# A fused graph kernel whose cosine stage normalises x2 on VectorE, where the scales are made, in place of ScalarE

## The chip, the cores and the metric

The kernel runs on one core of a Trainium2 chip. The metric is the device time of one execution, in microseconds (us). The core has five engines with instruction streams of their own, which meet only through semaphores: PE (TensorE, matmuls), DVE (VectorE), ACT (ScalarE), POOL (GpSimd; here it only issues indirect gathers and scatters) and SP (SyncE; here it only issues plain DMA transfers).

## What is computed

Four graph layers follow one another, each with a residual and a layer norm. x has 100,000 rows of 64 numbers, and there are 50,000 edges, sorted by `dst`:

```python
x = _layernorm(x + L0(x, ...))   # two SAGE convolutions, mean over neighbours
x = _layernorm(x + L1(x, ...))   # cosine similarity of projected rows weighs the edges
x = _layernorm(x + L2(x, ...))   # attention with four heads
x = _layernorm(x + L3(x, ...))   # mean of neighbours, one linear map
def _layernorm(x, axis=-1, eps=1e-05):
    m = jnp.mean(x, axis=axis, keepdims=True)
    v = jnp.var(x, axis=axis, keepdims=True)
    return (x - m) / jnp.sqrt(v + eps)
```

The change lies in the second of these norms, the one behind L1. What it makes is called x2 in the kernel.

## The kernel before

The program is a row of stages, each a block of five engine programs with a barrier between two stages. The stage of this case is `cosine_phase` (L1820); the stage behind it is `heads_phase`, for L2.

**Tiling.** The edges stand in 128 lanes of 392 columns, with one row of 64 numbers at each place. The stage takes the columns in NCH = 14 chunks of G = 28, so a chunk is a tile of 128 x 28 x 64 = 128 x 1792 float32. For a chunk POOL gathers 28 times a column of `x1t` and 28 times a column of `x1a` into `rows` (three buffers). PE turns and projects the rows in T = 7 steps, with ACT copying each step out of PSUM, first to `turned_rows`, then to `proj`. Then DVE computes in `messages(c)`: bias, products, norms, a running sum along the 28 columns (`chain`, L2013), and z, which it writes back into `rows`. Then come the norm's statistics and `var` (L2025, L491 to L495). SP stores z and x2 of the chunk.

**The norm of a chunk** crosses the two engines. ACT takes the root of `var` (L1954). DVE makes `scale` (L2032, L2034) and `shift` (L2037, in `scales`). ACT then makes x2 = z * scale + shift column by column, 28 instructions of 128 x 64 (L1960), each with its column of `scale` and `shift` as per-lane scalars, and raises `x2_ready`. POOL may gather into a buffer of `rows` only when x2 of the chunk that held it is made; the store of x2 is issued by SP after the store of the next chunk's z.

**The tail.** Between a chunk's norm and its successor's projections all engines do a share of another piece of work, `RowsThird` (tiles named `tl_`, L742 to L911): 78 tiles of plain rows, 28 of 128 lanes x 14 rows ("slot tiles") and then 50 of 125 lanes x 16 rows ("node tiles"). It is cut into 81 events, 5 or 6 for each chunk. In event e, ACT copies the turned rows of tile e (L843), takes a root (L848) of what DVE has just made for tile e-2 (L891 to L895), writes 28 columns (slot tile: L866, L869) or 16 columns (node tile: L869) of tile e-3, and takes the root for tile e-1 (L856). DVE runs at the head of each event L882 to L884 for tile e-3 and L891 to L895 for tile e-2, and then the sums and statistics for tile e-1 (L904, L908). SP loads a tile (L796) and stores finished ones (L806, L807; for node tiles L809). The finished rows stand in two buffers, so ACT's L869 for a tile waits until the store of the tile before the last one has landed.

**What sets the order** is the order of the code on each engine. On ACT, a chunk c begins with the norm of chunk c-1 (root, 28 columns), and then come the tail's events, the copies of the projections, and the lengths. On DVE, it begins with `scales(c-1)`, and then come the tail's events and `messages(c)`. Behind the last chunk stand its norm and that of one fix-up row per lane, and POOL's scatter of that row into x2 (L1901) after all stores of x2.

Of the kernel before, what the change touches and what calls it, by code (L numbers as in the profile page):

```python
# [5 lines left out]
ALU = mybir.AluOpType  # L6
# [55 lines left out]
def need(engine, sem, value):  # L62

    if value > 0:
        engine.wait_ge(sem, value)
# [1754 lines left out]
def cosine_phase(nc, m, node_tiles):  # L1820
# [6 lines left out]
    with Phase(nc, "cosine_") as ctx:  # L1827
# [108 lines left out]
        @block.scalar  # L1936
        def _(act):
            def lengths(c):
                act.wait_ge(biased, c + 1)
                need(act, sq_read, c)  # L1940
                act.activation(sq[:, :, :], proj[:, 0, :, :], ACT.Square).then_inc(squared, 1)
                act.wait_ge(sq_read, c + 1)
                act.activation(nrm[:, :, :], nrm[:, :, :], ACT.Sqrt).then_inc(rooted, 1)

            def copy_projection(c, q):
                act.wait_ge(projected, T * c + q + 1)
                if q == 0:
                    need(act, proj_used, c)
                act.copy(proj[:, 0, QC * q:QC * q + QC, :],
                         ps_q[(T * c + q) % 2][0:P, :].rearrange("p (a b) -> p a b", a=QC)).then_inc(proj_copied, 1)  # L1950

            def normalise(c, to, z_tile, cols):
                act.wait_ge(var_ready, c + 1)
                act.activation(scale[:, c % 2, 0:cols], var[:, 0:cols], ACT.Sqrt, bias=m.eps[:, 0:1], scale=1.0 / D  # L1954
                               ).then_inc(lane_rooted, 1)
                act.wait_ge(scale_ready, c + 1)
                if c < NCH:
                    need(act, x2_kept[c % 2], DMA * (c // 2))
                for j in range(cols):
                    ins = act.activation(to[:, j, :], z_tile[:, j, 0:D], ACT.Identity,  # L1960
                                         bias=shift[:, c % 2, j:j + 1], scale=scale[:, c % 2, j:j + 1])
                ins.then_inc(x2_ready, 1)

            for c in range(NCH):
                if c >= 1:
                    normalise(c - 1, x2m[:, (c - 1) % 2, :, :], rows[:, (c - 1) % B, :, :], G)
                for e in share(tail.events, c, NCH):
                    tail.scalar(act, e)
                for q in range(T):
                    act.wait_ge(turned, T * c + q + 1)  # L1970
                    need(act, projected, T * c + q - 1)
                    act.copy(turned_rows[:, (T * c + q) % 2, :], ps_t[(T * c + q) % 2][:, 0:QC * P]).then_inc(copied, 1)
                    if q:
                        copy_projection(c, q - 1)
                copy_projection(c, T - 1)
                lengths(c)
            normalise(NCH - 1, x2m[:, (NCH - 1) % 2, :, :], rows[:, (NCH - 1) % B, :, :], G)
            normalise(NCH, fix_x2, fix_z, 1)

        @block.vector  # L1980
        def _(vec):
            done = Steps(vec, step)

            def messages(c):
                h = c % 2
                both = proj[:, 0, :, :].rearrange("p g (a d) -> p (g a) d", a=2)
                wr, wc = proj[:, 0, :, 0:D], proj[:, 0, :, D:2 * D]
                vec.wait_ge(proj_copied, T * (c + 1))
                vec.tensor_tensor(both, both, over_rows(m.bg[:, :], P, 2 * G), ALU.add).then_inc(biased, 1)
                vec.wait_ge(biased, c + 1)  # L1990
                done.did(vec.tensor_tensor(prod[:, :, :], wr, wc, ALU.mult))
                vec.tensor_reduce(dot[:, :], prod[:, :, :], AX_X, ALU.add)
                own = rows[:, c % B, :, 0:D]
                vec.scalar_tensor_tensor(out=own, in0=wr, scalar=m.mix[:, 2:3], in1=own, op0=ALU.mult, op1=ALU.add
                                         ).then_inc(own_ready, 1)
                vec.wait_ge(squared, c + 1)
                vec.tensor_reduce(nrm[:, :, :], sq[:, :, :].rearrange("p g (a d) -> p g a d", a=2), AX_X, ALU.add).then_inc(sq_read, 1)
                vec.wait_ge(rooted, c + 1)
                done.did(vec.tensor_tensor(att[:, :], nrm[:, :, 0], nrm[:, :, 1], ALU.mult))
                done.did(vec.tensor_scalar(att[:, :], att[:, :], 1e-8, None, ALU.max))  # L2000
                done.did(vec.reciprocal(att[:, :], att[:, :]))
                done.did(vec.tensor_tensor(dot[:, :], dot[:, :], att[:, :], ALU.mult))
                vec.tensor_scalar(sim[:, 0, :], dot[:, :], 0.0, m.mix[:, 0:1], ALU.max, ALU.mult)
                done.did(vec.tensor_scalar(sim[:, 1, :], dot[:, :], 0.0, m.mix[:, 1:2], ALU.min, ALU.mult))
                done.did(vec.tensor_tensor(att[:, :], sim[:, 0, :], sim[:, 1, :], ALU.add))
                done.did(vec.tensor_tensor(att[:, :], att[:, :], m.b_base[:, chunk(c)], ALU.mult))
                need(vec, z_ready, c - 1)
                vec.tensor_tensor(chain[:, h, :, :], wc, over_cols(att[:, :], P, G), ALU.mult).then_inc(proj_used, 1)
                vec.wait_ge(proj_used, c + 1)
                for j in range(G):  # L2010
                    before = chain[:, 1 - h, G - 1, :] if j == 0 else chain[:, h, j - 1, :]
                    vec.wait_ge(scan, G * c + j + 1)
                    vec.scalar_tensor_tensor(out=chain[:, h, j, :], in0=before, scalar=m.b_same[:, c * G + j:c * G + j + 1],  # L2013
                                             in1=chain[:, h, j, :], op0=ALU.mult, op1=ALU.add).then_inc(scan, 1)
                vec.wait_ge(scan, G * (c + 1) + 1)
                vec.wait_ge(own_ready, c + 1)
                vec.tensor_tensor(own, own, chain[:, h, :, :], ALU.add).then_inc(z_ready, 1)
                vec.wait_ge(z_ready, c + 1)
                vec.tensor_copy(m.b_next[:, chunk(c)], rows[:, c % B, :, 2 * D])
                statistics(c, rows[:, c % B, :, 0:D], G)  # L2020

            def statistics(c, z_tile, cols):
                need(vec, scale_ready, c)
                for j in range(cols):
                    ins = vec.bn_stats(st[:, j, :], z_tile[:, j, :])  # L2025
                done.did(ins)
                deviation(vec, done, st[:, 0:cols, :], msum[:, 0:cols], mdif[:, 0:cols], var[:, 0:cols]).then_inc(var_ready, 1)

            def scales(c, cols):
                sc = scale[:, c % 2, 0:cols]  # L2030
                vec.wait_ge(lane_rooted, c + 1)
                done.did(vec.reciprocal(sc, sc))  # L2032
                if c < NCH:
                    done.did(vec.tensor_tensor(sc, sc, m.b_last[:, chunk(c)], ALU.mult))  # L2034
                else:
                    done.did(vec.tensor_tensor(sc, sc, m.b_ends[:, 0:1], ALU.mult))
                vec.scalar_tensor_tensor(out=shift[:, c % 2, 0:cols], in0=msum[:, 0:cols], scalar=-0.5, in1=sc,  # L2037
                                         op0=ALU.mult, op1=ALU.mult).then_inc(scale_ready, 1)

            vec.memset(prod[:, :, :], 0.0).then_inc(xs_zero, 1)  # L2040
            vec.memset(chain[:, 1, :, :], 0.0).then_inc(scan, 1)
            vec.wait_ge(padded, DMA)
            for c in range(NCH):
                if c >= 1:
                    scales(c - 1, G)
                for e in share(tail.events, c, NCH):
                    tail.vector(vec, e)
                messages(c)
            scales(NCH - 1, G)
            vec.wait_ge(carried, 1)  # L2050
            vec.wait_ge(fix_in, DMA)
            vec.tensor_tensor(fix_z[:, 0, :], fix_z[:, 0, :], ps_t[0][0:P, 0:D], ALU.add).then_inc(fixed, 1)
            vec.wait_ge(fixed, 1)
            statistics(NCH, fix_z, 1)
            scales(NCH, 1)
            vec.wait_ge(x2_ready, NCH + 1)
            vec.tensor_copy(fix_z[:, 0, :], fix_x2[:, 0, :]).then_inc(fixed, 1)
            vec.wait_ge(fix_carried, 1)
            vec.tensor_copy(m.carry_x2[:, :], ps_t[1][0:P, 0:D])
# [412 lines left out]
```

## Time and profile before

| | us |
|---|---|
| median of 3 runs | 6739.32 |
| the runs | 6737.3 to 6750.61 |
| the profiled execution | 6759.99 |
| its span | 6758.0 |
| cosine stage with its tail, in that span | about 2797 to 4344 |
| DVE busy in 2796 to 4345 | 868.07 |
| ACT busy in 2796 to 4345 | 925.17 |
| POOL busy in 2796 to 4345 | 827.64 |
| PE busy in 2796 to 4345 | 528.57 |

One execution was profiled. Times in the rows are microseconds from the span's start; a row of the timeline gives start, duration, engine, line, operation, the tiles, the count of merged instructions, and in brackets how long the engine sat idle before and what released it. A row of the waits gives the waiting line, the line it waited for, and the total, the count and the longest wait. An engine's idle time costs something only where that engine, or one that waits for it, sets the end.

### The profile page before, as it was taken

To read this page: it belongs to the slowest core of one execution; us is meant where nothing else is said; L and a number is where in the kernel's file an instruction comes from. 1 tells how busy PE (TensorE), PEld (TensorE's weight loads), DVE (VectorE), ACT (ScalarE), POOL (GpSimd) and SP (SyncE) were. 2 spreads that over 40 slices of the span, in tenths; PEclk is the share of its full clock that TensorE was granted. 3 is DMA by queue.
4 is the path that set the end of the run, shared out by engine and by line. 5 is a ranking of instruction groups with operands and counts; after the bars stand their busy time and mean duration, and the time that the engine had idled before them with its cause. 6 is when DMAs were issued, how large, how long until landed. Compare 5 with 4: busy or idle time off the path is not lost. (4 is left out here: it accounts for less than half of the span.)

```text
span 6758.0 us, 56444 instructions
## 1 busy us (share of the span) xinstructions
PE 2434.3 (36%) x13505; PEld 2115.1 (31%) x13505; DVE 3573.4 (53%) x11523; ACT 2927.3 (43%) x7164; POOL 4102.5 (61%) x3941
## 2 busy tenths in 40 slices
PE   2555554066343433232334433233400014443342
PEld 1444443044243433122323433233400013433332
DVE  4555554656445455445466566466565534544442
ACT  2344443177444444356765655422322225552332
POOL 5777775477673341277546552277657776664666
PEclk8677777577666665565666656566755556665555
DMA  2333433133333433233332332244322224434331
GB/s 80 100 106 105 122 112 99 41 113 115 105 94 96 110 99 96 75 80 115 102 99 88 108 96 78 78 96 97 83 106 85 85 75 129 135 127 97 83 81 38
DMA packets 627874, 646.87 MB, mean 96 GB/s; under 512 B 475991, under 2 KB 496091, under 8 KB 627538
## 3 DMA queue, kind: packets, MB, share of 16 engines
q1 hardware_dynamic: 501650, 523.72, 25.1%
q0 software_dynamic: 125888, 119.48, 8.3%
q8 instruction: 112, 1.84, 0.1%
q14 instruction: 224, 1.84, 0.1%
HBM read 314.94 MB, written 338.42 MB: 97 GB/s over the span
## 5 line engine op out<-in xcount | busy, mean ns | idle before, releaser
L1482 POOL DMA_INDIRECT second_rows<-h1n,gnn_a_src x392 | 390.8, 997 | 428.4 <-PEq L1560 300.1
L1889 POOL DMA_INDIRECT cosine_rows<-x1t,gnn_b_from x392 | 385.5, 983 | 368.0 <-ACT cosine_x2m L1960 217.9
L2279 POOL DMA_INDIRECT x3t<-third_rows_x3f,gnn_b_first_to x392 | 436.4, 1113 | 200.1 <-issue 123.2
L1493 POOL DMA_INDIRECT out<-last_out,gnn_a_to x392 | 397.2, 1013 | 244.9 <-issue 121.1
L832 PE MATMUL cosine_tl_ps_o<-gnn_wy,cosine_tl_tcp 128*125 128x128 f32 (+1 forms) x1192 | 258.1, 402 | 788.7 <-ACT cosine_tl_tcp L843 584.1
L1325 POOL DMA_INDIRECT h1n<-spread_rows,gnn_a_to x392 | 398.1, 1016 | 226.6 <-issue 119.9
L1893 POOL DMA_INDIRECT cosine_rows<-x1a,gnn_b_dst x392 | 439.3, 1121 | 119.5 <-issue 119.5
L2289 POOL DMA_INDIRECT xsrc<-third_rows_x3e,gnn_b_pos x392 | 394.6, 1007 | 187.7 <-issue 123.8
L1487 POOL DMA_INDIRECT first_rows<-in_x,by_dst_a_dst x392 | 426.3, 1087 | 119.5 <-issue 119.5
L832 PEld LDWEIGHTS cosine_tl_ps_o<-gnn_wy,cosine_tl_tcp 128*125 128x125 f32 (+1 forms) x1192 | 237.9, 304 | 811.3 <-ACT cosine_tl_tcp L843 811.3
L2116 POOL DMA_INDIRECT heads_rows<-x2t,gnn_b_next x392 | 410.1, 1046 | 133.1 <-issue 124.4
L1482 POOL DMA_INDIRECT first_rows<-in_x,gnn_a_src x392 | 408.7, 1042 | 119.3 <-issue 119.3
L869 ACT ACTIVATE cosine_tl_x3t<-cosine_tl_y,cosine_tl_shift,cosine_tl_scale 125x64 f32<-125x64 f32 (+1 forms) x1192 | 402.9, 431 | 33.1 <-DMA x3t<-cosine_tl_x3t 33.1
L1532 PE MATMUL second_ps_t<-gnn_ident,second_rows 128*128 128x128 f32 x392 | 102.3, 414 | 513.7 <-DVE second_rows L1641 267.8
L215 ACT COPY first_srt_load<-first_srt_load 128x1024 f32<-128x1024 f32 x136 | 142.2, 1046 | 321.8 <-DVE first_srt_load L298 208.7
L990 ACT ACTIVATE third_rows_no_outt<-third_rows_no_u,third_rows_no_shift,third_rows_no_scale 125x64 f32<-125x64 f32 x800 | 270.4, 429 | 0.5 <-DVE third_rows_no_shift L1011 0.5
L1532 PEld LDWEIGHTS second_ps_t<-gnn_ident,second_rows 128*128 128x128 f32 x392 | 77.9, 236 | 523.2 <-DVE second_rows L1641 271.7
L1001 DVE TENSOR_TENSOR third_rows_no_u<-third_rows_no_ps_o,gnn_b 125x512 f32<-125x512 f32 x100 | 68.7, 690 | 325.0 <-PE third_rows_no_ps_o L968 324.4
L961 PE MATMUL third_rows_no_ps_t<-gnn_ident,third_rows_no_xt 125*128 125x125 f32 x400 | 91.3, 405 | 378.9 <-DMA third_rows_no_xt<-x3t 378.9
L2351 DVE SCALAR_TENSOR_TENSOR third_rows_x3f<-third_rows_x3f,gnn_b_same,third_rows_x3m 128x64 f32<-128x64 f32 x392 | 111.7, 285 | 204.0 <-DMA x3t<-third_rows_x3f,gnn_b_first_to 143.2
L1542 PE MATMUL last_ps_o<-gnn_w,last_turned_rows 128*128 128x64 f32 x784 | 154.4, 370 | 173.4 <-ACT last_turned_rows L1613 173.4
L1636 DVE SCALAR_TENSOR_TENSOR first_chain<-first_chain,gnn_a_same,first_rows 128x64 f32<-128x64 f32 x392 | 111.7, 285 | 189.8 <-DMA first_rows<-in_x,by_dst_a_dst 176.7
(523 smaller groups left out, 9896.5 us busy)
## 6 DMA issues: line engine op xcount, KB each, us to landing
first_nf_xt<-in_x SPq DMA_DIRECT2D x50, 500.0 KB
h1n<-first_nf_h1t SPq DMA_DIRECT2D x50, 500.0 KB
cosine_tl_xt<-x1t SPq DMA_DIRECT2D x50, 500.0 KB
x3t<-cosine_tl_x3t SPq DMA_DIRECT2D x50, 500.0 KB
third_rows_no_xt<-x3t SPq DMA_DIRECT2D x50, 500.0 KB
out<-third_rows_no_outt SPq DMA_DIRECT2D x50, 500.0 KB
spread_ns_xt<-in_x SPq DMA_DIRECT2D x31, 500.0 KB
x1t<-spread_ns_x1t SPq DMA_DIRECT2D x31, 500.0 KB
```

The source lines that it names most:

```text
L832: ins = pe.matmul(self.ps_o[s][0:p, q * P:(q + 1) * P], self.tcp[:, s, q * p:(q + 1) * p], self.m.wy2[:, :], start=True, stop=True)
L869: ins = act.activation(self.x3t[0:p, h, j, :], self.y[0:p, r, j, :], ACT.Identity, bias=self.shift[0:p, r, j:j + 1], scale=self.scale[0:p, ...
L990: ins = act.activation(self.outt[:, h, j, :], self.u[:, h, j, :], ACT.Identity, bias=self.shift[:, h, j:j + 1], scale=self.scale[:, h, j:j ...
L1325: pool.indirect_dma_start(out=m.h1n, out_offset=at(m.a_to[:, k:k + 1]), in_=rows[:, c % 3, j, :], in_offset=None, bounds_check=N - 1, oob_ ...
L1482: pool.indirect_dma_start(out=rows[:, h, j, 0:D], out_offset=None, in_=source_tables[0], in_offset=at(m.a_src[:, c * G + j:c * G + j + 1]) ...
L1487: pool.indirect_dma_start(out=rows[:, h, j, D:2 * D], out_offset=None, in_=source_tables[1], in_offset=at(m.a_dst[:, c * G + j:c * G + j + ...
L1493: pool.indirect_dma_start(out=source_tables[0], out_offset=at(m.a_to[:, c * G + j:c * G + j + 1]), in_=out[:, c % 2, j, :], in_offset=None ...
L1889: pool.indirect_dma_start(out=rows[:, h, j, 0:D], out_offset=None, in_=m.x1t, in_offset=at(m.b_from[:, k:k + 1])).then_inc(rows_in[h], DMA)
L1893: pool.indirect_dma_start(out=rows[:, h, j, D:D + ROW2], out_offset=None, in_=m.x1a, in_offset=at(m.b_dst[:, k:k + 1])).then_inc(rows_in[h ...
L2116: pool.indirect_dma_start(out=rows[:, h, j, D:2 * D], out_offset=None, in_=m.x2t, in_offset=at(m.b_next[:, k:k + 1])).then_inc(rows_in[h], ...
L2279: pool.indirect_dma_start(out=m.x3t, out_offset=at(m.b_first_to[:, k:k + 1]), in_=x3f[:, c % 2, j, :], in_offset=None, bounds_check=S + m. ...
L2289: pool.indirect_dma_start(out=m.xsrc, out_offset=at(m.b_pos[:, k:k + 1]), in_=x3e[:, c % 2, j, :], in_offset=None, bounds_check=S - 1, oob ...
```

## The change

The 28 instructions of ACT that make x2 go, and `scales` of DVE becomes `normalise`: behind `shift` it makes x2 itself with two instructions over the whole chunk, a product with `scale` and a sum with `shift`, each of the two small tiles read as if it were repeated along the 64 numbers of a row (`over_cols`). The wait for the earlier store from the same x2 buffer (`x2_kept`) moves with it to DVE. What is left on ACT is the root, now called `root`. The fix-up row behind the last chunk goes the same way.

```diff
-            def normalise(c, to, z_tile, cols):
+            def root(c, cols):
                 act.wait_ge(var_ready, c + 1)
                 act.activation(scale[:, c % 2, 0:cols], var[:, 0:cols], ACT.Sqrt, bias=m.eps[:, 0:1], scale=1.0 / D
                                ).then_inc(lane_rooted, 1)
-                act.wait_ge(scale_ready, c + 1)
-                if c < NCH:
-                    need(act, x2_kept[c % 2], DMA * (c // 2))
-                for j in range(cols):
-                    ins = act.activation(to[:, j, :], z_tile[:, j, 0:D], ACT.Identity,
-                                         bias=shift[:, c % 2, j:j + 1], scale=scale[:, c % 2, j:j + 1])
-                ins.then_inc(x2_ready, 1)
...
-            def scales(c, cols):
+            def normalise(c, to, z_tile, cols):
...
                 vec.scalar_tensor_tensor(out=shift[:, c % 2, 0:cols], in0=msum[:, 0:cols], scalar=-0.5, in1=sc,
                                          op0=ALU.mult, op1=ALU.mult).then_inc(scale_ready, 1)
+                if c < NCH:
+                    need(vec, x2_kept[c % 2], DMA * (c // 2))
+                vec.wait_ge(scale_ready, c + 1)
+                done.did(vec.tensor_tensor(to, z_tile, over_cols(sc, P, cols), ALU.mult))
+                vec.tensor_tensor(to, to, over_cols(shift[:, c % 2, 0:cols], P, cols), ALU.add).then_inc(x2_ready, 1)
```

On DVE, at the start of the second chunk, where the norm of the first one ends and the tail's first event begins (`cosine_tl_r` is the root that ACT's L848 and L856 exchange with DVE), this stood in a row before:

```order
L495 SCALAR_TENSOR_TENSOR cosine_var<-cosine_mdif,cosine_var 128x28
L2032 RECIPROCAL cosine_scale<-cosine_scale 128x28
L2034 TENSOR_TENSOR cosine_scale<-cosine_scale,gnn_b_last 128x28
L2037 SCALAR_TENSOR_TENSOR cosine_shift<-cosine_msum,cosine_scale 128x28
L882 RECIPROCAL cosine_tl_r<-cosine_tl_r 128x14
L883 TENSOR_TENSOR cosine_tl_scale<-cosine_tl_r 128x14
```

At the same place it is now (the file has fewer lines ahead of this place, so the same instructions stand at lower line numbers):

```order
L495 SCALAR_TENSOR_TENSOR cosine_var<-cosine_mdif,cosine_var 128x28
L2025 RECIPROCAL cosine_scale<-cosine_scale 128x28
L2027 TENSOR_TENSOR cosine_scale<-cosine_scale,gnn_b_last 128x28
L2030 SCALAR_TENSOR_TENSOR cosine_shift<-cosine_msum,cosine_scale 128x28
L2035 TENSOR_TENSOR cosine_x2m<-cosine_rows,cosine_scale 128x1792
L2036 TENSOR_TENSOR cosine_x2m<-cosine_x2m,cosine_shift 128x1792
L882 RECIPROCAL cosine_tl_r<-cosine_tl_r 128x14
L883 TENSOR_TENSOR cosine_tl_scale<-cosine_tl_r 128x14
```

Two instructions of 128 x 1792 stand between `shift` and the tail's first instruction, L882.

On ACT, at the same start of the second chunk, this stood in a row before, from the root to the writes of the tail's first event:

```order
L1954 ACTIVATE cosine_scale<-cosine_var,gnn_eps 128x28
L1960 ACTIVATE cosine_x2m<-cosine_rows,cosine_shift,cosine_scale 128x64 x28
L843 COPY cosine_tl_tcp<-cosine_tl_ps_t 128x512
L843 COPY cosine_tl_tcp<-cosine_tl_ps_t 128x384
L848 ACTIVATE cosine_tl_r<-cosine_tl_r,gnn_eps 128x14
L866 ACTIVATE cosine_tl_x2t<-cosine_tl_y,cosine_tl_shift,cosine_tl_r 128x64 x14
```

and now:

```order
L1954 ACTIVATE cosine_scale<-cosine_var,gnn_eps 128x28
L843 COPY cosine_tl_tcp<-cosine_tl_ps_t 128x512
L843 COPY cosine_tl_tcp<-cosine_tl_ps_t 128x384
L848 ACTIVATE cosine_tl_r<-cosine_tl_r,gnn_eps 128x14
L866 ACTIVATE cosine_tl_x2t<-cosine_tl_y,cosine_tl_shift,cosine_tl_r 128x64 x14
```

The 28 columns between the root and the tail's first copy are gone.

## Rows read from the trace of the kernel before

**Rows 1.** Waits in the cosine stage: who waits for whom, total, times, longest.
```profile
ACT cosine_scale L1954 <- DVE cosine_var L495: 276.4, 14, 19.8
DVE cosine_proj L1989 <- ACT cosine_proj L1949: 261.3, 14, 49.0
...
POOL cosine_rows L1889 <- ACT cosine_x2m L1960: 217.9, 8, 40.4
```

**Rows 2.** Groups of instructions, cosine stage: count | busy us, mean ns | idle before.
```profile
L1960 ACT ACTIVATE cosine_x2m<-cosine_rows,cosine_shift,cosine_scale 128x64 f32<-128x64 f32 x392 | 131.3, 426 | 11.7 <-DVE cosine_shift L2037 11.7
...
L2013 DVE SCALAR_TENSOR_TENSOR cosine_chain<-cosine_chain,gnn_b_same 128x64 f32<-128x64 f32 x392 | 111.7, 285 | 14.0
...
L1994 DVE SCALAR_TENSOR_TENSOR cosine_rows<-cosine_proj,gnn_mix,cosine_rows 128x1792 f32<-128x1792 f32 x14 | 29.1, 2076 | 0.0
...
L2008 DVE TENSOR_TENSOR cosine_chain<-cosine_proj,cosine_att 128x1792 f32<-128x1792 f32 x14 | 28.3, 2025 | 0.5
```

**Rows 3.** Timeline of ACT at a norm followed by slot tiles.
```profile
3302.49 0.32 ACT L1954 ACTIVATE cosine_scale<-cosine_var,gnn_eps 128x28 f32<-128x28 f32 x1 [19.70 <-DVE cosine_var L495]
3303.65 9.38 ACT L1960 ACTIVATE cosine_x2m<-cosine_rows,cosine_shift,cosine_scale 128x64 f32<-128x64 f32 x28 [0.84 <-DVE cosine_shift L2037]
...
3313.78 0.31 ACT L848 ACTIVATE cosine_tl_r<-cosine_tl_r,gnn_eps 128x14 f32<-128x14 f32 x1
```

**Rows 4.** Timeline of DVE at the same place.
```profile
3303.43 0.19 DVE L2037 SCALAR_TENSOR_TENSOR cosine_shift<-cosine_msum,cosine_scale 128x28 f32<-128x28 f32 x1
...
3304.66 0.17 DVE L895 TENSOR_TENSOR cosine_tl_r<-cosine_tl_r,cosine_tl_var 128x14 f32<-128x14 f32 x1
```

**Rows 5.** Timeline of ACT at a norm followed by node tiles.
```profile
3723.91 9.38 ACT L1960 ACTIVATE cosine_x2m<-cosine_rows,cosine_shift,cosine_scale 128x64 f32<-128x64 f32 x28 [0.84 <-DVE cosine_shift L2037]
...
3734.12 0.31 ACT L848 ACTIVATE cosine_tl_r<-cosine_tl_r,gnn_eps 125x16 f32<-125x16 f32 x1
3734.33 5.40 ACT L869 ACTIVATE cosine_tl_x3t<-cosine_tl_y,cosine_tl_shift,cosine_tl_scale 125x64 f32<-125x64 f32 x16
...
3774.35 5.41 ACT L869 ACTIVATE cosine_tl_x3t<-cosine_tl_y,cosine_tl_shift,cosine_tl_scale 125x64 f32<-125x64 f32 x16 [1.43 <-DMA x3t<-cosine_tl_x3t]
```

**Rows 6.** Waits of ACT from 3517.5 to 4223, the seven norms before node tiles.
```profile
ACT cosine_scale L1954 <- DVE cosine_var L495: 138.3, 7, 19.8
...
ACT cosine_tl_x3t L869 <- DMA x3t<-cosine_tl_x3t: 33.1, 26, 2.1
```

**Rows 7.** Stretches around rows 5: busy us by engine, PEclk, DMA share, GB/s.
```profile
3728.00:3738.00 10.00, 4.19 (x19) 4.20 (x20) 1.73 (x12) 10.00 (x31) 2.70 (x3) 0.50 0.34 131
3738.00:3746.00 8.00, 5.53 (x31) 4.78 (x29) 5.22 (x29) 8.00 (x26) 5.87 (x8) 0.71 0.36 89
3746.00:3774.00 28.00, 15.62 (x76) 13.98 (x77) 17.72 (x96) 22.27 (x66) 21.30 (x23) 0.62 0.43 145
```

**Rows 8.** Timeline at the stage's end: ACT, SP's store of x2, POOL.
```profile
4319.70 9.38 ACT L1960 ACTIVATE cosine_x2m<-cosine_rows,cosine_shift,cosine_scale 128x64 f32<-128x64 f32 x28 [0.83 <-DVE cosine_shift L2037]
...
4329.11 0.33 SPq L1860 DMA_DIRECT2D x2t<-cosine_x2m  x1
...
4335.11 1.00 POOL L1901 DMA_INDIRECT x2t<-cosine_fix_x,gnn_b_end_to  x1 [13.66 <-issue]
4344.85 0.96 POOL L2116 DMA_INDIRECT heads_rows<-x2t,gnn_b_next  x1 [8.75 <-POOLq L58]
```

**Rows 9.** Timeline of POOL before and after a norm.
```profile
3705.03 2.77 POOL L1893 DMA_INDIRECT cosine_rows<-x1a,gnn_b_dst  x1 [0.30 <-issue]
3708.11 0.97 POOL L1893 DMA_INDIRECT cosine_rows<-x1a,gnn_b_dst  x1 [0.30 <-issue]
3734.07 0.94 POOL L1889 DMA_INDIRECT cosine_rows<-x1t,gnn_b_from  x1 [24.99 <-ACT cosine_x2m L1960]
```

**Rows 10.** Two projection phases, first turned copy to L1989: stretches as in rows 7.
```profile
3873.44:3883.51 10.07, 9.46 (x84) 9.40 (x84) 0.00 (x1) 7.58 (x15) 7.63 (x9) 1.00 0.24 54
4077.07:4090.11 13.04, 12.43 (x84) 12.37 (x84) 0.00 (x0) 7.78 (x15) 9.99 (x11) 0.74 0.22 45
```

More of the change, by code:

```diff
@@ L1955, in normalise @@
                                ).then_inc(lane_rooted, 1)
-                act.wait_ge(scale_ready, c + 1)
-                if c < NCH:
-                    need(act, x2_kept[c % 2], DMA * (c // 2))
-                for j in range(cols):
-                    ins = act.activation(to[:, j, :], z_tile[:, j, 0:D], ACT.Identity,
-                                         bias=shift[:, c % 2, j:j + 1], scale=scale[:, c % 2, j:j + 1])
-                ins.then_inc(x2_ready, 1)
             for c in range(NCH):
                 if c >= 1:
-                    normalise(c - 1, x2m[:, (c - 1) % 2, :, :], rows[:, (c - 1) % B, :, :], G)
+                    root(c - 1, G)
                 for e in share(tail.events, c, NCH):
@@ L1976, in _ @@
                 lengths(c)
-            normalise(NCH - 1, x2m[:, (NCH - 1) % 2, :, :], rows[:, (NCH - 1) % B, :, :], G)
-            normalise(NCH, fix_x2, fix_z, 1)
+            root(NCH - 1, G)
+            root(NCH, 1)
         @block.vector
@@ L2044, in _ @@
                 if c >= 1:
-                    scales(c - 1, G)
+                    normalise(c - 1, x2m[:, (c - 1) % 2, :, :], rows[:, (c - 1) % B, :, 0:D], G)
                 for e in share(tail.events, c, NCH):
@@ L2048, in _ @@
                 messages(c)
-            scales(NCH - 1, G)
+            normalise(NCH - 1, x2m[:, (NCH - 1) % 2, :, :], rows[:, (NCH - 1) % B, :, 0:D], G)
             vec.wait_ge(carried, 1)
@@ L2054, in _ @@
             statistics(NCH, fix_z, 1)
-            scales(NCH, 1)
+            normalise(NCH, fix_x2[:, :, :], fix_z[:, :, :], 1)
             vec.wait_ge(x2_ready, NCH + 1)
```

## The prediction

> **What bounds the kernel now.** I read the waits of the cosine stage first. Two of them stand against each other [rows 1]: ACT waits 276.4 us in 14 pieces for the `var` of DVE, and DVE waits 261.3 us in 14 pieces for ACT's projections. So neither engine is the bound through the stage; a chunk is one chain that changes from one engine to the other. While DVE runs `messages`, ACT is idle. From the root on, ACT leads: it writes the 28 columns of x2, goes through the tail's events, and copies the projections, and DVE waits for it. POOL waits too, 217.9 us in 8 pieces, for the buffer that the norm frees, so it has time in hand. What lies on ACT between the root and the projections is therefore on the path that sets the end, and the 28 columns lie there.
>
> The place itself is plain in the timeline. ACT takes the root at 3302.49, starts the columns at 3303.65, and comes to the tail's L848 at 3313.78 [rows 3]. DVE has ended `shift` at 3303.62 and L895, from which L848 takes its root, at 3304.83 [rows 4]. L848 could have run some 9 us earlier: only the 28 columns held it.
>
> **What ACT loses.** 392 instructions, 131.3 us busy [rows 2]; pipelined, a chunk's 28 take 9.38 us [rows 3]. That is not the gain, because the work goes to an engine on which the next step depends.
>
> **What DVE gets.** Two operations of 128 x 1792 float32, one strided operand and one repeated along the row. The nearest row has that form: L2008 multiplies strided `proj` by `att` read the same way in 2025 ns; L1994 with three operands takes 2076 [rows 2]. The second waits for the first, some 0.04 us each. I take 2 x (2.025 + 0.035) = 4.12 us a chunk. From below, 4.05; from above, with 2.076 each, 4.2. The wait for `x2_kept` costs nothing: that store was issued about one chunk earlier.
>
> **What is on the path now.** Behind the pair on DVE stand L882 to L895, and ACT waits at L848 for the last. DVE begins the pair where ACT began the columns; L895 ends 3304.83 - 3303.65 = 1.18 us after that point today [rows 3, 4]. So L848 starts 4.12 + 1.18 + 0.04 = 5.34 us after it, in place of 3313.78 - 3303.65 = 10.13: **4.8 us earlier**. The copies L843 are done in the meantime. At a node norm it is 3734.12 - 3723.91 = 10.21 today [rows 5], so 4.9. The rest of DVE's event (L904, L908, statistics) still ends under ACT's 16 or 28 columns, 5.4 us or more [rows 5].
>
> **Does the 4.8 reach the chunk's end?** Thirteen norms are followed by tail events. Rows 6 divide them.
> - Five norms stand before 3517.5, and ACT's columns of the tail wait for no store there. The events are ACT's own pace, and each passes on 4.8: 5 x 4.8 = 24.0.
> - Seven stand between 3517.5 and 4223 [rows 6]. There ACT waits 26 times, 33.1 us, for stores of node tiles. At 3774.35 the last event of a chunk began when a store landed, not when ACT was free [rows 5], so the transfers set the pace. What they do is seen in three stretches [rows 7]: 131 GB/s until 3738, while the burst of the chunk's start drains; 89 GB/s for 8 us; then 145 GB/s for 28 us. The dip is where the first node tile's store is late: ACT ends that tile at 3734.33 + 5.40 = 3739.7. Started 4.9 us earlier, the store is queued at 3734.8, while the burst still drains, and the dip can be filled. It is worth (145 - 89) x 8 / 145 = 3.1 us. I take off 0.4, because POOL's gathers also start 5 us earlier and share those transfers: 5 x (145 - 131) / 145 = 0.5. So 2.7 each, 7 x 2.7 = 18.9; the bounds are 0 (all lost in the queue) and 4.9.
> - One norm remains, at 4223, behind which the tail runs out of tiles and has no such wait: 4.9.
> - The norm of the last chunk has no tail behind it, but the stage's end hangs on it. x2 is complete 9.38 us after 4319.70, its store goes at 4329.11, POOL's scatter at 4335.11, and the next stage's first gather at 4344.85 [rows 8]. The pair ends at 4319.70 + 4.12 = 4323.8, so the store goes 5.3 us earlier. The fix-up row's arithmetic runs meanwhile. 5.3.
>
> **Sum.** 24.0 + 18.9 + 4.9 + 5.3 = 53.1 us. The profiled execution of 6759.99 would become 6707; it lies 20.7 above the median of the runs. Carried over in microseconds, the median 6739.32 becomes **6686**.
>
> **A rule that speaks against it: the port.** POOL's gather at 3705.03 took 2.77 us beside L2008, and the next 0.97 [rows 9]: a wide DVE operation with two operands in SBUF holds POOL up by some 1.8. The Trainium skill, "SBUF — State Buffer", Who interferes with whom, says that such an instruction contends with a GpSimd instruction that reads SBUF, and whoever comes second waits it out. By that rule, were POOL the bound, 13 x 2 x 1.8 = 47 us would be taken back. But POOL stood idle for 24.99 us over this very norm [rows 9], and in eight chunks altogether [rows 1]. The sum gets nothing for it.
>
> **Rivals.**
> *The node tiles' transfers give nothing back.* If the queue is full from the burst onwards, an earlier store only waits longer, and the seven norms give 0: 53.1 - 18.9 = 34.2, so 6705. For it: the 26 waits, and a DMA share of only 0.34 to 0.43 while ACT waits [rows 7], so that the limit is not that of all 16 DMA engines. Against it: the dip to 89. The Trainium skill, "DMA: Bandwidth & Descriptors", Why a DMA increments its semaphore by 16 and not by 1, says that a transfer runs on the largest number of engines up to 16 that divides its slowest dimension. 125 lanes would get 5 of 16, a share of 0.31; by that rule, the trace agrees with 0.34 beside the gathers, and the queue for node tiles is narrow.
>
> *All of it arrives.* If the transfers shift with ACT, the seven give 7 x 4.9 = 34.3: total 68.5, so 6671. For it: the stores are issued by ACT's progress. Against: stores that land late already.
>
> *POOL or the clock takes it back.* The projection phase took 10.07 us where PE's granted clock was 1.00 (2.4 GHz) throughout, and 13.04 where it was 0.74, between the two levels [rows 10]; PE was busy through both. The earlier events change what PE does just before. From the middle of the two, 11.55, a move to either end on 13 chunks costs or gives 13 x 1.49 = 19 us. That loss on top of the first rival leaves 34.2 - 19 = 15 us, 6724; the port's price, taken whole, leaves 53 - 47 = 6, 6733. So some 6730.
>
> *Slower: the pair is dear on DVE.* The place is the same, between `shift` and L882, where ACT waits at L848. It breaks even where the pair takes 4.12 + 4.8 = 8.9 us, 4.5 for each operation. If an operand that changes every 64 numbers cost as much as a step per column, each operation would be 28 steps as in the running sum, L2013, 28 x 0.285 = 8.0 us [rows 2], and the pair 16.0: 7.1 us later at 13 norms, 6.6 at the last, 99 us in all, so 6838. Against it: L2008 has just such an operand at 2025 ns [rows 2].
>
> *Nothing changes hands.* The order on both engines shows the 28 columns gone and the pair in place, so this has no share.
>
> **How the numbers follow.** Forecast, 6686: 0.52. No gain at node tiles, 6705: 0.22. All of it, 6671: 0.16. Taken back, near 6730: 0.06. Slower, 6838: 0.04. The range runs from 6664 (all of it, with 7 us from the clock) to 6714 (nothing at the node tiles, with 9 us lost to the clock). A measurement of this kernel can tell about 0.2%, 13.5 us, from no change; the first three cases are beyond that. Faster 0.90, same 0.06, slower 0.04.
>
> **What would show it.** DVE's two new groups at about 2.02 us each; L848 starting about 6.5 us after the root in place of 11.3; before node tiles, a shorter dip behind the burst, with ACT's waits for stores grown from 33.1 to about 7 x 2.2 = 15 us more, since what does not arrive turns into that wait; the stage's end some 53 us earlier with the stages behind unchanged; POOL's wait for x2 kept. The prediction is wrong if the pair takes more than 8 us, if the first slot chunks gain clearly less than 4.8, or if the node chunks keep their period of today.

## The result, and the profile after

| | before | after |
|---|---|---|
| median, us | 6744.97 (4 runs) | 6687.18 (4 runs, 6683.07 to 6695.01) |
| ratio | | 0.9916, 95% interval 0.9899 to 0.9933 |
| the profiled execution / its span | 6759.99 / 6758.0 | 6695.01 / 6693.1 |
| first root of the stage to the next stage's first instruction | 1402.0 | 1350.9 |
| sum of the projection phases of chunks 1 to 13 | 153.0 | 157.4 |

The kernel is faster by 0.84%, 57.8 us by the medians, where the forecast was 6686. Line numbers of after are smaller behind the changed lines: L1982 is L1989 of before, L2001 is L2008, L2006 is L2013, L2025 to L2030 are L2032 to L2037, L2114 is L2116. The pair is L2035 and L2036.

The waits of the stage, as in [rows 1]:
```profile
ACT cosine_scale L1954 <- DVE cosine_var L495: 283.1, 15, 19.8
DVE cosine_proj L1982 <- ACT cosine_proj L1949: 274.1, 14, 50.8
POOL cosine_rows L1889 <- DVE cosine_x2m L2036: 175.6, 8, 29.1
...
ACT cosine_tl_r L848 <- DVE cosine_tl_r L895: 70.5, 15, 5.4
```
The two that stand against each other are as large as before, so the stage is still one chain that changes between ACT and DVE. POOL's wait for x2 is shorter (217.9 before) and still there. The last row is new: ACT now waits at L848 behind the pair.

The groups of the stage, as in [rows 2]:
```profile
L2006 DVE SCALAR_TENSOR_TENSOR cosine_chain<-cosine_chain,gnn_b_same 128x64 f32<-128x64 f32 x392 | 111.7, 285 | 14.0
...
L2035 DVE TENSOR_TENSOR cosine_x2m<-cosine_rows,cosine_scale 128x1792 f32<-128x1792 f32 x14 | 28.3, 2025 | 1.3
L2036 DVE TENSOR_TENSOR cosine_x2m<-cosine_x2m,cosine_shift 128x1792 f32<-128x1792 f32 x14 | 28.3, 2024 | 0.5
```
The pair took 2025 and 2024 ns, what L2008 had shown. ACT's 131.3 us of columns are gone, and DVE has 56.6 us more; neither figure is the gain.

The norm before slot tiles, ACT and then DVE, at the place of [rows 3, 4]:
```profile
3282.61 0.32 ACT L1954 ACTIVATE cosine_scale<-cosine_var,gnn_eps 128x28 f32<-128x28 f32 x1 [19.76 <-DVE cosine_var L495]
3282.83 0.95 ACT L843 COPY cosine_tl_tcp<-cosine_tl_ps_t 128x512 f32<-128x512 f32 x2
3289.22 0.31 ACT L848 ACTIVATE cosine_tl_r<-cosine_tl_r,gnn_eps 128x14 f32<-128x14 f32 x1 [5.44 <-DVE cosine_tl_r L895]
...
3283.54 0.19 DVE L2030 SCALAR_TENSOR_TENSOR cosine_shift<-cosine_msum,cosine_scale 128x28 f32<-128x28 f32 x1
3283.83 2.02 DVE L2035 TENSOR_TENSOR cosine_x2m<-cosine_rows,cosine_scale 128x1792 f32<-128x1792 f32 x1
3285.89 2.02 DVE L2036 TENSOR_TENSOR cosine_x2m<-cosine_x2m,cosine_shift 128x1792 f32<-128x1792 f32 x1
...
3289.01 0.17 DVE L895 TENSOR_TENSOR cosine_tl_r<-cosine_tl_r,cosine_tl_var 128x14 f32<-128x14 f32 x1
```
L848 comes 3289.22 - 3282.61 = 6.61 us after the root, and came 11.29 after it before: 4.68 us earlier here. The copies L843 run under the pair.

The same before node tiles, at the place of [rows 5], and the waits of ACT over the seven norms there, as in [rows 6]:
```profile
3689.91 0.32 ACT L1954 ACTIVATE cosine_scale<-cosine_var,gnn_eps 128x28 f32<-128x28 f32 x1 [19.75 <-DVE cosine_var L495]
...
3696.66 5.40 ACT L869 ACTIVATE cosine_tl_x3t<-cosine_tl_y,cosine_tl_shift,cosine_tl_scale 125x64 f32<-125x64 f32 x16
...
3711.59 0.77 ACT L869 ACTIVATE cosine_tl_x3t<-cosine_tl_y,cosine_tl_shift,cosine_tl_scale 125x64 f32<-125x64 f32 x2 [1.57 <-DMA x3t<-cosine_tl_x3t]
```
```profile
ACT cosine_tl_x3t L869 <- DMA x3t<-cosine_tl_x3t: 41.2, 27, 2.3
```
ACT's first tile starts earlier, and the third one waits for a store (the last row shows only the part of that tile up to the end of the stretch that was read). The waits grew from 33.1 us in 26 pieces to 41.2 in 27: part of the gain became waiting.

The three stretches behind that root, in the columns of [rows 7]:
```profile
3695.09:3705.09 10.00, 6.80 (x37) 6.47 (x38) 8.44 (x45) 8.64 (x27) 6.60 (x7) 0.59 0.39 139
3705.09:3713.09 8.00, 4.43 (x27) 4.04 (x26) 6.49 (x41) 6.43 (x20) 5.91 (x7) 0.81 0.42 146
3713.09:3741.09 28.00, 16.57 (x85) 14.65 (x84) 16.11 (x92) 22.05 (x65) 21.30 (x23) 0.69 0.43 147
```
131, 89 and 145 GB/s have become 139, 146 and 147: the dip is filled at this norm.

The stage's end, as in [rows 8]; DVE, SP, POOL:
```profile
4269.14 2.02 DVE L2036 TENSOR_TENSOR cosine_x2m<-cosine_x2m,cosine_shift 128x1792 f32<-128x1792 f32 x1
...
4271.19 0.33 SPq L1860 DMA_DIRECT2D x2t<-cosine_x2m  x1
...
4277.16 1.00 POOL L1901 DMA_INDIRECT x2t<-cosine_fix_x,gnn_b_end_to  x1 [7.24 <-issue]
4286.88 0.97 POOL L2114 DMA_INDIRECT heads_rows<-x2t,gnn_b_next  x1 [8.72 <-POOLq L58]
```
From the last root (4265.85) to the next stage's first gather it is 21.03 us, where it was 4344.85 - 4318.55 = 26.30 before.

POOL's gathers beside a pair, in one of the first three norms, where POOL is still gathering then; as in [rows 9]:
```profile
2935.40 0.95 POOL L1893 DMA_INDIRECT cosine_rows<-x1a,gnn_b_dst  x1 [0.30 <-issue]
2936.65 2.61 POOL L1893 DMA_INDIRECT cosine_rows<-x1a,gnn_b_dst  x1 [0.30 <-issue]
2939.56 1.75 POOL L1893 DMA_INDIRECT cosine_rows<-x1a,gnn_b_dst  x1 [0.30 <-issue]
2941.62 0.94 POOL L1893 DMA_INDIRECT cosine_rows<-x1a,gnn_b_dst  x1 [0.30 <-issue]
```
L2035 of this norm runs from 2936.41 and L2036 from 2938.47. The pair does hold POOL up, by 1.66 and 0.81 us here. The pairs of the first three norms meet gathers like this; those of the other eleven meet none.

Where the 51.1 us inside the stage came from, against the terms of the sum. Norms are numbered like their chunks, from 0. A tail's gain is taken from the root to the first turned copy of the next chunk, so that the projection phase stands apart:

| term | predicted | measured |
|---|---|---|
| slot norms 0 to 3 | 4 x 4.8 = 19.2 | 4.92 + 4.91 + 4.83 + 4.61 = 19.3 |
| norm 4, slot tiles and then the first node tiles | 4.8 | 2.7 |
| node norms 5 to 11 | 7 x 2.7 = 18.9 | 4.42, 2.61, 3.40, 3.86, 3.46, 3.37, 3.22: 24.3 |
| norm 12 | 4.9 | 4.0 |
| projection phases | 0 | -4.5 |
| stage's end | 5.3 | 5.3 |
| sum | 53.1 | 51.1 |

The other 13.8 us by which the profiled spans differ lie where the change doesn't reach, 6.8 before the stage's first root and 7.0 behind the next stage's start. In the nine profiles of this study the first of these two times runs from 2922.7 to 2942.1 and the second from 2405.0 to 2420.5. The two kernels without the change have the longest first times. Whether some of these us belong to the change is not shown: a kernel's median less its time in the stage is 5336 to 5337 us in after, but 5342 to 5345 in two others with the change and 5340 to 5345 in before. So experiments are read in the stage as well as by the medians.

### The profile page after: what moved, and what is told of

Read it like the earlier page. It is cut to its first block and busy times, and to the rows that moved or that the text cites. A ratio compares the mean times of both kernels' runs of the same rounds, so it can differ in the third digit from the quotient of the medians.

```text
span 6693.1 us, 56081 instructions
## 1 busy us (share of the span) xinstructions
PE 2413.2 (36%) x13505; PEld 2097.5 (31%) x13505; DVE 3629.8 (54%) x11553; ACT 2798.7 (42%) x6771; POOL 4102.3 (61%) x3941
## 5 line engine op out<-in xcount | busy, mean ns | idle before, releaser
L1889 POOL DMA_INDIRECT cosine_rows<-x1t,gnn_b_from x392 | 388.9, 992 | 326.0 <-DVE cosine_x2m L2036 175.6
L2114 POOL DMA_INDIRECT heads_rows<-x2t,gnn_b_next x392 | 407.3, 1039 | 134.4 <-issue 125.7
L869 ACT ACTIVATE cosine_tl_x3t<-cosine_tl_y,cosine_tl_shift,cosine_tl_scale 125x64 f32<-125x64 f32 (+1 forms) x1192 | 402.7, 427 | 43.9 <-DMA x3t<-cosine_tl_x3t 43.9
L1542 PEld LDWEIGHTS last_ps_o<-gnn_w,last_turned_rows 128*128 128x128 f32 x784 | 156.4, 297 | 178.9 <-ACT last_turned_rows L1613 178.9
```

The lines of the kernel that those rows point to most:

```text
L869: ins = act.activation(self.x3t[0:p, h, j, :], self.y[0:p, r, j, :], ACT.Identity, bias=self.shift[0:p, r, j:j + 1], scale=self.scale[0:p, ...
L1542: ins = pe.matmul(ps_o[n % NO][0:P, col * D:(col + 1) * D], turned_rows[:, (T * c + q) % 2, r * P:(r + 1) * P], weight[:, :], start=True, ...
L1889: pool.indirect_dma_start(out=rows[:, h, j, 0:D], out_offset=None, in_=m.x1t, in_offset=at(m.b_from[:, k:k + 1])).then_inc(rows_in[h], DMA)
L2114: pool.indirect_dma_start(out=rows[:, h, j, D:2 * D], out_offset=None, in_=m.x2t, in_offset=at(m.b_next[:, k:k + 1])).then_inc(rows_in[h], ...
```

## Experiments

The theory: the gain is the time by which L848 comes earlier, as far as node transfers let it through. The rivals: it comes from POOL, which gets its buffer earlier; or the queue of node tiles is not what holds part of it back.

**again.** The changed kernel once more.

> The changed kernel once more, beside the kernel before on one chip, for a narrower interval. Expected from the first comparison: ratio near 0.9916, so some 57 us faster.

Measured: 6688.14 (5 runs), ratio 0.9915 (0.9902 to 0.9929), and 1351.0 us from the first root to the next stage. The stage as a whole repeats to 0.1 us in these two profiles, so differences of some us in it can be read. Its single terms repeat less well: norm 4 gains 1.8 us here (2.7 in the table), norms 5 to 11 gain 24.8 (24.3), and one norm differs by up to 0.9.

**both.** DVE makes x2 as in after, and ACT keeps its 28 columns, which read another tile and write a spare one.

```diff
                                ).then_inc(lane_rooted, 1)
+                act.wait_ge(scale_ready, c + 1)
+                for j in range(cols):
+                    act.activation(spare[:, j, :], chain[:, (c % NCH) % 2, j, :], ACT.Identity,
+                                   bias=shift[:, c % 2, j:j + 1], scale=scale[:, c % 2, j:j + 1])
```

> DVE makes x2 with the two wide operations as in the changed kernel, and raises x2_ready as early, but ACT keeps 28 column instructions at their old place, which write to a spare tile that nobody reads (they read the running sum in place of z). Theory (ACT's columns lay on the chain of each chunk): L848 again starts about 11.3 us after the root, and the time goes back to that of the kernel before, 6738 to 6747. Rival (the gain came from x2 being ready earlier, which frees POOL's buffers earlier): the time stays near 6687.

Measured: 6738.99 (11 runs), ratio 0.9992 (0.9983 to 1.0001). The timeline of ACT at a slot norm (its lines are one higher, two behind L1954):
```profile
3283.07 0.32 ACT L1955 ACTIVATE cosine_scale<-cosine_var,gnn_eps 128x28 f32<-128x28 f32 x1 [19.75 <-DVE cosine_var L495]
3284.23 9.38 ACT L1959 ACTIVATE cosine_spare<-cosine_chain,cosine_shift,cosine_scale 128x64 f32<-128x64 f32 x28 [0.84 <-DVE cosine_shift L2035]
3293.52 0.94 ACT L843 COPY cosine_tl_tcp<-cosine_tl_ps_t 128x512 f32<-128x512 f32 x2
3294.36 0.31 ACT L848 ACTIVATE cosine_tl_r<-cosine_tl_r,gnn_eps 128x14 f32<-128x14 f32 x1
```
L848 is back at 11.29 us after the root, and the gain is gone, although x2 is ready early and POOL's buffer with it. From the first root to the last one it takes 1376.65 us, as before (1376.45); only 3.3 us at the stage's end are kept. The POOL rival falls: what counts is what stands on ACT ahead of L848.

**pair_triple.** The pair runs three times (the same result each time), 12.4 us in place of 4.1.

```diff
                 vec.wait_ge(scale_ready, c + 1)
+                for _ in range(2):
+                    done.did(vec.tensor_tensor(to, z_tile, over_cols(sc, P, cols), ALU.mult))
+                    done.did(vec.tensor_tensor(to, to, over_cols(shift[:, c % 2, 0:cols], P, cols), ALU.add))
                 done.did(vec.tensor_tensor(to, z_tile, over_cols(sc, P, cols), ALU.mult))
```

> The changed kernel with the pair of wide operations run three times over (the last run's result stays), 12.4 us in place of 4.1. Theory (the pair stands on the chain and breaks even with ACT's columns at 8.9 us): L848 starts 13.6 + 1.2 = 14.8 us after the root, 8.2 later than in the changed kernel and 3.5 later than before, at 13 norms; slower than the kernel before by 40 to 50 us, 6780 to 6795. Rival (DVE has slack at this place and hides most of it): under 6742.

Measured: 6796.52 (6 runs), ratio 1.0074 (1.0055 to 1.0094), some 50 us slower than before. The timeline of ACT at a slot norm:
```profile
3298.24 0.32 ACT L1954 ACTIVATE cosine_scale<-cosine_var,gnn_eps 128x28 f32<-128x28 f32 x1 [19.78 <-DVE cosine_var L495]
...
3313.10 0.31 ACT L848 ACTIVATE cosine_tl_r<-cosine_tl_r,gnn_eps 128x14 f32<-128x14 f32 x1 [13.68 <-DVE cosine_tl_r L895]
```
14.86 us after the root, 3.57 later than before. Over the 13 norms it is 3.4 to 3.6 later, 44.7 together, and from the first root to the last one the stage is 1422.94 - 1376.45 = 46.5 us longer. So the pair stands on the chain with its whole length. The time over before also fits the break-even worked out: 12.4 - 8.9 = 3.5 us for each norm.

**after_split and before_split.** To see what the node transfers keep back, each load and each store of a node tile is cut into lanes 0 to 119 and lanes 120 to 124, in after and in before. The counts that are waited for follow.

```diff
+    def parts(self, k):
+        return [(0, P)] if self.of_slots(k) else [(0, 120), (120, LANES)]
...
-                sp.dma_start(self.xt[0:p, k % 3, 0:cols, :], source).then_inc(self.x_in[k % 3], DMA)
+                for a, b in self.parts(k):
+                    sp.dma_start(self.xt[a:b, k % 3, 0:cols, :], source[a:b]).then_inc(self.x_in[k % 3], DMA)
...
-            sp.dma_start(self.x3_nodes[:, there, :], self.x3t[0:p, k % 2, :, :]).then_inc(self.kept[k % 2], DMA)
+            for a, b in self.parts(k):
+                sp.dma_start(self.x3_nodes[a:b, there, :], self.x3t[a:b, k % 2, :, :]).then_inc(self.kept[k % 2], DMA)
```

> The changed kernel with each load and store of a node tile cut into two transfers, lanes 0 to 119 and lanes 120 to 124. Theory (a transfer of 125 lanes runs on few DMA engines, and this sets the pace of the node tiles): ACT's waits for the stores of x3 fall from about 44 us to under 5, a node event takes 6.64 us, each of the seven norms before node tiles gains about 7.3 us, with the others about 53 us in all: 6625 to 6645. Rival (the waits come from the gathers beside them or from the rate of the memory, not from the number of engines): no change, 6680 to 6692.

> The kernel before, with each load and store of a node tile cut into lanes 0 to 119 and 120 to 124. Theory (in the kernel before, too, the transfers of node tiles set the pace there): from a norm to the projections 57 us becomes 51.4 (11.4 to L848, then six events of 6.64), 38 us in all, and some 5 to 13 more if the projections behind node tiles run at the higher granted clock, as they did with the cut transfers in the changed kernel: 6690 to 6705. Against the changed kernel with cut transfers (6624) this leaves 66 to 81 us for the change, in place of 54: with the queue out of the way each of the 13 norms passes on its full 4.8 to 4.9. Rival (the change frees transfers, too, and the two gains are one): 6665 to 6680, 40 to 55 above 6624.

Measured: after_split 6623.62 (5 runs), ratio 0.9829 (0.9816 to 0.9843); before_split 6706.99 (6 runs), ratio 0.9938 (0.992 to 0.9957). Each lies 1 to 2 us outside what was expected. The three stretches of after_split, from the same norm's root on, 0.2 us further from it than those of after:
```profile
3667.00:3677.00 10.00, 6.97 (x38) 6.64 (x39) 8.45 (x46) 8.81 (x27) 6.59 (x7) 0.63 0.61 175
3677.00:3685.00 8.00, 4.20 (x26) 4.00 (x26) 6.49 (x41) 8.00 (x26) 6.08 (x7) 0.76 0.65 181
3685.00:3713.00 28.00, 19.26 (x131) 18.25 (x131) 15.95 (x91) 26.46 (x77) 21.30 (x23) 0.82 0.52 130
```
The share of the DMA engines rises from 0.42 to 0.65, ACT is busy 8.00 of 8.00 us, and its waits for stores are gone in both kernels. The last stretch has fewer GB/s because the tail now ends inside it, at 3707.05.

In this pair of kernels the change is worth 6706.99 - 6623.62 = 83 us by the medians (79 where each is set against the kernel before as it ran beside it) and 1354.1 - 1281.7 = 72.4 in the stage, against 51.1 without the cut. Their 13 tails differ by 62.6 us, 4.82 each and none under 4.6, which is the 4.8 that was worked out from before; without the cut they gave 50.3. So the queue of node tiles kept 12.3 us, and it is what stood between the forecast and the case that everything arrives.

Of the other 8.9 us that the two worths differ by, 8.8 stand in the projection phases: without the cut these lost 4.5 us from before to after, with it they win 4.3. Two of them, first of after and then of after_split, in the columns of [rows 10]:
```profile
3743.62:3755.30 11.68, 11.06 (x84) 11.01 (x84) 0.00 (x0) 7.68 (x15) 8.66 (x10) 0.85 0.19 42
3833.56:3846.31 12.75, 12.14 (x84) 12.07 (x84) 0.01 (x1) 7.77 (x15) 9.70 (x11) 0.76 0.24 54
```
```profile
3707.06:3717.17 10.11, 9.46 (x84) 9.40 (x84) 0.00 (x1) 7.61 (x15) 7.67 (x9) 1.00 0.19 28
```
The work is the same 84 matmuls. The granted clock was 0.85 and 0.76 in after, between the two levels of 1.2 and 2.4 GHz, and 1.00 (2.4 GHz) in after_split. In the 28 us ahead of the phase at 3743.62 PE had been busy for 15.80 us in after, at 0.70, and ahead of the one at 3707.06 in after_split for 16.89, at 0.76. This does not settle what sets the clock: ahead of chunk 6 of before PE had been busy for 18.18 of 28 us, at 0.55, and the phase behind ran at 0.85.

**pair_late.** The pair moves behind the chunk's tail events on DVE, ahead of `messages`, so that it is not ahead of L848 either. `normalise` is split for this into `scales` and the pair; behind the last chunk both are called in a row, which is left out below.

```diff
                 if c >= 1:
-                    normalise(c - 1, x2m[:, (c - 1) % 2, :, :], rows[:, (c - 1) % B, :, 0:D], G)
+                    scales(c - 1, G)
                 for e in share(tail.events, c, NCH):
                     tail.vector(vec, e)
+                if c >= 1:
+                    normalise(c - 1, x2m[:, (c - 1) % 2, :, :], rows[:, (c - 1) % B, :, 0:D], G)
                 messages(c)
```

> The changed kernel with DVE's two wide operations moved behind the tail's events of the chunk, just ahead of messages(c), where DVE waits some 15 us for the projections. Theory (the pair's 4.1 us still stands on the chain, ahead of L882 to L895): L848 starts 2.4 us after the root in place of 6.5, five norms before slot tiles and the last norm with a tail gain 4.1 each, about 25 us; the seven norms before node tiles gain 0 to 0.7 each, because the transfers have no gap left there; x2 is ready some 60 us later, and POOL bears it: 6652 to 6668. Rival (early release of POOL's buffers is what pays): slower than the changed kernel, over 6690.

Measured: 6674.65 (4 runs), ratio 0.9897 (0.9882 to 0.9912): faster than after, but by 13.5 us, less than expected. DVE at the end of a slot chunk:
```profile
3315.11 2.03 DVE L2038 TENSOR_TENSOR cosine_x2m<-cosine_rows,cosine_scale 128x1792 f32<-128x1792 f32 x1 [0.26 <-issue]
3317.17 2.03 DVE L2039 TENSOR_TENSOR cosine_x2m<-cosine_x2m,cosine_shift 128x1792 f32<-128x1792 f32 x1
3333.67 3.89 DVE L1982 TENSOR_TENSOR cosine_proj<-cosine_proj,gnn_bg 128x3584 f32<-128x3584 f32 x1 [14.47 <-ACT cosine_proj L1949]
```
There the pair ends 14.47 us before DVE goes on; it costs nothing. The pair is L2038 and L2039 there. L848 comes 2.3 to 2.4 us after the root. From root to root, norms 0 to 4 gain 24.8 us over after (5 x 4.1 = 20.5 and more; norm 4 alone 8.1), norm 12 gains 1.4, and norms 5 to 11 lose 5.5: 20.7 in the stage, of which the medians show 13.5. In the tails alone norm 12 gains 0.2 where 4.1 had been expected. The waits over the seven:
```profile
PEld cosine_tl_ps_t L825 <- DMA cosine_tl_xt<-x1t: 104.4, 34, 4.5
...
ACT cosine_tl_x3t L869 <- DMA x3t<-cosine_tl_x3t: 52.6, 34, 2.1
```
Both transfers are late now; after had 56.9 and 41.2 us over the same norms. The dip had been filled by the first 4.8 us, and an earlier start finds a full queue; late_split, next, bears this out. Why the node norms even lose a little I have not settled.

**late_split.** Both edits together: the cut and the late pair.

> Both edits: cut transfers, and the pair of wide operations moved behind the tail's events. Theory (without the queue, the pair's 4.1 us on the chain counts before node tiles too): 13 x 4.1 = 53 us below the changed kernel with cut transfers, 6565 to 6585. Rival (before node tiles something else is next, the loads or DVE's own pace): only the five norms before slot tiles and the last gain, 6595 to 6605.

Measured: 6574.8 (5 runs), ratio 0.9739 (0.9718 to 0.976). That is 48.8 us less than after_split by the medians and 49.6 in the stage, where 13 x 4.1 = 53 was the most that the late pair was expected to give, and 172 less than before. With the cut the late pair's gain also comes at node norms, 3.2 to 4.1 us in each tail; ACT's waits for stores over these (L874 is L869 there) are what is left of 52.6 us:
```profile
ACT cosine_tl_x3t L874 <- DMA x3t<-cosine_tl_x3t: 2.1, 4, 0.9
```
This kernel beats both that were compared.

## Why the prediction was right, by its own steps

- **What bounds the stage.** Right: a chain through ACT, and the 28 columns ahead of L848. both shows it by putting columns back, pair_triple by lengthening what took their place.
- **The pair's cost.** 2.025 + 2.024 us, from L2008's 2.025, and 4.08 from the start of the first to the end of the second; the bounds of 4.05 and 4.2 were narrow and held.
- **4.8 at each norm.** Right at the slot norms (19.3 of 19.2), and 4.82 on the mean once the queue was out of the way. Norm 4 was put with the slot norms because its waits had not been there before; but its tail ends with node tiles, and once ACT was early a store made it wait for 1.89 us. At norm 12, too, a wait of 0.7 us for a store came up that had been ruled out; it gained 4.0 in place of 4.9. A step that waits for nothing in the profile can have slack smaller than what one is about to take from it.
- **2.7 at node norms.** Mis-sized: 3.5. The mechanism, the filled dip, is seen in the stretches. The dip alone had been put at 3.1 before 0.4 was taken off for POOL's gathers; 3.1 would have been nearer, and that deduction does not show. (The working itself gives 0.5, so 2.6.) In keeping with the larger gain, ACT's waits for stores grew by 8.1 us and not by 15. The single norms gained 2.6 to 4.4; what sets them apart is open.
- **The clock.** Set at zero with 19 us either way, around the middle of two phases, 11.55; the mean of all thirteen was 11.77. The phases took 4.5 us more, which is what chunks 5 and 9 took more (the others balance out): 10.11 and 10.07 us at 1.00 in before, 11.99 and 12.75 at 0.81 and 0.76 in after. That, norm 4 and norm 12 are the losses that the excess at node norms paid for, down to 2.0 us.
- **The port.** It was seen and priced at nothing. The first three pairs did slow gathers, by 1.66 + 0.81 = 2.5 us where measured against the 2 x 1.8 that had been priced, and POOL still waited 175.6 us for x2. The Trainium skill, "SBUF — State Buffer", Who interferes with whom, has DVE and GpSimd share a port pair under a lock that one of them holds: the trace agrees, with gathers of 2.61 and 1.75 us beside the pair against 0.95. It had no price because POOL was not the bound.
- **The end.** 5.3 of 5.3.
- **The rivals.** "Nothing back" falls with 24.3 us at node norms. "All of it" falls with the 12.3 that the queue kept; with the cut, tails and end give 62.6 + 5.2 = 67.8 of its 68.5. "Taken back" was right in its sign for the clock and far off in size. "Slower" falls with 2025 ns, and pair_triple shows that its break-even of 8.9 us had been right.
- **Luck.** The stage gave 51.1 and not 53.1, and the median fell by 57.8 and 54.0 in two comparisons. That 6686 was met within 2 us owes something to terms that cancel and to variation in the other stages.

## What to carry to other kernels

Where two engines hand work to each other, an operation costs what it puts ahead of the next thing that the other engine waits for, not its busy time: 131 us less on ACT and 57 more on DVE gave 51, and the same pair behind the tail's events on DVE, where that engine waits anyway, left the chain. Where part of the gain turns into waits for transfers, look at the transfers' shape before giving up the rest: cutting 125 lanes into 120 and 5 gave 64.5 us beside the change, and only 39.7 without it. A step that waits for nothing may be just on time; work out its slack before passing the whole gain through it.

## What was not expected of the hardware

- With transfers of 125 lanes most of the DMA engines' time went unused, though ACT and PE waited for them: over the tails of norms 5 to 10 the share was 0.44 to 0.45 in after, with the gathers in it, and 0.65 to 0.67 in after_split, with 120 + 5 lanes. The Trainium skill, "DMA: Bandwidth & Descriptors", Why a DMA increments its semaphore by 16 and not by 1, says that a DMA is spread over the largest number of engines up to 16 that divides the slowest dimension of both sides, so 5 for 125 lanes, and 15 and 5 for the two parts. The shares agree with it. Whether more transfers in flight at once, rather than wider ones, gave part of the gain was not tested apart.
- The same projection phase took 10.1 to 13.0 us, with the granted clock at 1.00 or between the levels. In chunks 5 to 12 it was 11.6 to 12.8 us in after, and 10.1 in seven of the eight in after_split, where the tails ahead have no waits for transfers. But slot chunks have next to no such waits for stores in either kernel, and took 10.7 to 13.0 in after_split too; and chunk 9 of before took 10.07 behind a tail with such waits. So the waits alone do not decide it; what does is open. An edit can so win or lose some us in a phase that it doesn't touch.
